# Expert rows added into the output by chained accumulating scatters

### Which function is being tuned?

```python
def reference(x, ctx_2048, L0_xattn_ssm_kernel, L0_xattn_D, L0_ffn_Wr, L0_ffn_Wg, L0_ffn_Wu, L0_ffn_Wd):
    def _L0_ffn_ref(x, Wr, Wg, Wu, Wd):
        probs = jax.nn.softmax(x @ Wr, axis=-1)
        topk_w, topk_idx = jax.lax.top_k(probs, K)
        topk_w = topk_w / jnp.sum(topk_w, axis=-1, keepdims=True)
        output = jnp.zeros_like(x)
        for i in range(E):
            sel = topk_idx == i
            w_i = jnp.sum(topk_w * sel.astype(x.dtype), axis=-1, keepdims=True)
            h = jax.nn.silu(x @ Wg[i]) * (x @ Wu[i])
            e_out = h @ Wd[i]
            output = output + w_i * e_out
        return output
    x = x + _L0_xattn_ref(ctx_2048, ctx_2048, _layernorm(x, axis=-1), L0_xattn_ssm_kernel, L0_xattn_D, 8)
    x = x + _L0_ffn_ref(_layernorm(x, axis=-1), L0_ffn_Wr, L0_ffn_Wg, L0_ffn_Wu, L0_ffn_Wd)
    return x
```

### What does the change do?

The output rows first receive x plus attention, stored as each quarter of `X` is complete. Each scatter adds its 128 rows to the output rows in DRAM, and waits until the scatter before it has landed, because the two choices of a row lie in different blocks. The routing computes the row of the output in place of the row of the choice; padding slots get an index past the end, which the scatter leaves out. The loads, additions and stores after the scatters are gone.

```diff
@@ sync
+            def store_x1(g):
+                sp.wait_ge(s_kept, g + 1)
+                for n in (2 * g, 2 * g + 1):
+                    sp.dma_start(tile_rows(out, n), X[:, n, :]).then_inc(s_x1d, 16)
...
+                if h in (11, 15):
+                    store_x1((h - 11) // 4)
+            store_x1(2)
+            store_x1(3)
...
-            for s in range(4):
-                sp.wait_ge(s_scat[s], 16 * len(range(s, NBLK, 4)))
-            for g, tiles in enumerate(PAIR):
-                sp.dma_start(C[:, tiles, :], y_dt[:, 0, tiles, :]).then_inc(s_yld[g], 16)
-                sp.dma_start(Y2[:, tiles, :], y_dt[:, 1, tiles, :]).then_inc(s_yld[g], 16)
-            for g in range(NG):
-                sp.wait_ge(s_sum, g + 1)
-                sp.dma_start(tile_rows(out, 2 * g), X[:, 2 * g, :]).then_inc(s_out, 16)
-            sp.wait_ge(s_out, 16 * B)
+            sp.wait_ge(s_x1d, 16 * B)
+            sp.wait_ge(s_scat, 16 * NBLK)
@@ gpsimd
                     n = k - 7
                     if n == 0:
                         pool.wait_ge(s_rows, 2)
+                        pool.wait_ge(s_x1d, 16 * B)
+                    else:
+                        pool.wait_ge(s_scat, 16 * n)
                     pool.wait_ge(s_ys, n + 1)
-                    pool.indirect_dma_start(y_d, bass.IndirectOffsetOnAxis(ap=dst_row[:, n:n + 1], axis=0),
-                                            ys[:, n % 4, :], None).then_inc(s_scat[n % 4], 16)
+                    pool.indirect_dma_start(out_rows, bass.IndirectOffsetOnAxis(ap=dst_row[:, n:n + 1], axis=0),
+                                            ys[:, n % 4, :], None, bounds_check=T - 1, oob_is_err=False,
+                                            compute_op=ALU.add).then_inc(s_scat, 16)
@@ scalar
                     if c >= 6:
-                        act.wait_ge(s_scat[s], 16 * (i + (c - 2) // 4))
+                        act.wait_ge(s_scat, 16 * (k - 5))
...
-            for g in range(NG):
-                act.wait_ge(s_sum, g + 1)
-                act.dma_start(tile_rows(out, 2 * g + 1), X[:, 2 * g + 1, :]).then_inc(s_out, 16)
@@ vector, routing
-            n = mark(total(tok_f[:], index_ps[:, 0:2, :].rearrange("p n k -> p k n")))
+            dve.wait_ge(s_const, 22)
+            for j, at in ((3, out_lo), (4, out_hi)):
+                tt(payload[:, :, j, :], at_blk,
+                   at[:].rearrange("p k a b -> p (k a b)").unsqueeze(2).to_broadcast([P, NT, NBLK]),
+                   ALU.mult).then_inc(s_pay, 1)
...
@@ vector, end
-            for c, tiles in enumerate(PAIR):
-                dve.wait_ge(s_yld[c], 2 * 16)
-                step(tt(X[:, tiles, :], X[:, tiles, :], C[:, tiles, :], ALU.add))
-                tt(X[:, tiles, :], X[:, tiles, :], Y2[:, tiles, :], ALU.add).then_inc(s_sum, 1)
@@ tensor, routing
-            for g, first in ((0, 0), (1, B)):
-                for n in range(first, NT):
-                    last = nc.tensor.matmul(count_ps[:, g, :], at_row[:, n, :], at_blk[:, n, :], start=n == first,
-                                            stop=n == NT - 1)
+            pe.wait_ge(s_pay, 4)
+            for n in range(NT):
+                last = nc.tensor.matmul(place_ps.rearrange("p n k -> p (n k)"), at_row[:, n, :],
+                                        payload[:, n, 2:5].rearrange("p n k -> p (n k)"), start=n == 0,
+                                        stop=n == NT - 1)
```

More of the change, by code:

```diff
@@ L65, in xattn_moe_kernel @@
     SNAP = 1.5 * 2 ** 30
+    WHOLE = 1.5 * 2 ** 23
     CLOCK0, CLOCK_C, CLOCK1, CLOCK2 = 6, 4, 6, 4
@@ L78, in xattn_moe_kernel @@
     xn_d = nc.dram_tensor("xn_rows", (T, L), F32, kind="Internal").ap()
-    y_d = nc.dram_tensor("choice_rows", (K * T + NBLK * P, L), F32, kind="Internal").ap()
+    out_rows = out.rearrange("b c l -> (b c) l")
     xn_dt = xn_d.rearrange("(b p) l -> p b l", p=P)
-    y_dt = y_d[0:K * T].rearrange("(c b p) l -> p c b l", p=P, c=K)
     with ExitStack() as stack:
@@ L125, in xattn_moe_kernel @@
         tile_at = sb("tile_at", [P, NT, NBLK], BF16)
-        spare = sb("spare", [P, NBLK])
+        quarter = sb("quarter", [P, 1])
+        out_lo = sb("out_lo", [P, K, B // 2, 2])
+        out_hi = sb("out_hi", [P, K, B // 2, 2])
         stats = sb("stats", [P, B, 6])
@@ L163, in xattn_moe_kernel @@
             "p (n g k) -> p n g k", n=NT, g=3)
-        payload = C[:].rearrange("p b l -> p (b l)")[:, 4 * F:].bitcast(BF16)[:, 0:NT * 3 * NBLK].rearrange(
-            "p (n g k) -> p n g k", n=NT, g=3)
+        payload = C[:].rearrange("p b l -> p (b l)")[:, 4 * F:].bitcast(BF16)[:, 0:NT * 5 * NBLK].rearrange(
+            "p (n g k) -> p n g k", n=NT, g=5)
         at_blk = payload[:, :, 2, :]
@@ L169, in xattn_moe_kernel @@
         row_f = sb("row_f", [P, NBLK])
-        tok_f = sb("tok_f", [P, NBLK])
         empty = sb("empty", [P, NBLK])
@@ L191, in xattn_moe_kernel @@
         qT = Q[:].rearrange("p b l -> p (b l)").rearrange("p (g q c) -> p g q c", g=NG, q=2 * LT)
-        Y2 = oT[:].rearrange("p g q c -> p (g q c)").rearrange("p (b l) -> p b l", l=L)
         X1_bank = [TA, TA, TA, TB]
@@ L199, in xattn_moe_kernel @@
         index_ps = Z1[:, 0, 0:2 * NBLK].rearrange("p (n k) -> p n k", n=2)
-        count_ps = Z1[:, 1, 3 * NBLK:5 * NBLK].rearrange("p (n k) -> p n k", n=2)
+        place_ps = Z1[:, 1, 3 * NBLK:6 * NBLK].rearrange("p (n k) -> p n k", n=3)
         wslot_ps = Z1[:, 1, 0:3 * NBLK].rearrange("p (n k) -> p n k", n=3)
@@ L269, in xattn_moe_kernel @@
         s_ys = sem("s_ys")
[L270 to L273, removed]
+        s_scat = sem("s_scat")
+        s_x1d = sem("s_x1d")
         s_kept = sem("s_kept")
@@ L404, in _ @@
             iota(tile_at[:], [[0, K], [P, B], [0, NBLK]])
-            iota(spare[:], [[P, NBLK]], base=K * T, rows=1)
-            pool.wait_ge(s_const, 12)
+            iota(out_lo[:], [[0, K], [HG * G, B // 2], [0, 2]])
+            iota(out_hi[:], [[0, K], [0, B // 2], [HB * P, 2]], rows=P)
+            pool.wait_ge(s_const, 13)
             nc.gpsimd.affine_select(out=before[:], in_=ones[:], compare_op=ALU.is_gt, fill=0.0, base=0,
@@ L410, in _ @@
             nc.gpsimd.tensor_scalar(iota_bp[:], iota_bp[:], SNAP, None, ALU.add).then_inc(s_const, 1)
+            nc.gpsimd.tensor_scalar(quarter[:], part[:], 1.0 / HB, 0.5 / HB - 0.5, ALU.mult, ALU.add
+                                    ).then_inc(s_const, 1)
+            pool.wait_ge(s_const, 17)
+            nc.gpsimd.tensor_scalar(quarter[:], quarter[:], WHOLE, None, ALU.add).then_inc(s_const, 1)
+            pool.wait_ge(s_const, 18)
+            nc.gpsimd.tensor_scalar(quarter[:], quarter[:], WHOLE, None, ALU.subtract).then_inc(s_const, 1)
+            pool.wait_ge(s_const, 19)
+            nc.gpsimd.tensor_scalar(out_lo[:], out_lo[:], quarter[:, 0:1], None, ALU.add).then_inc(s_const, 1)
+            nc.gpsimd.tensor_scalar(quarter[:], quarter[:], float(HB * P), None, ALU.mult).then_inc(s_const, 1)
+            pool.wait_ge(s_const, 21)
+            nc.gpsimd.tensor_scalar(out_hi[:], out_hi[:], quarter[:, 0:1], None, ALU.subtract).then_inc(s_const, 1)
             w_hi_f = w_hi[:].bitcast(F32)
@@ L666, in _ @@
             dve.wait_ge(s_route, 1)
-            dve.wait_ge(s_const, 15)
+            dve.wait_ge(s_const, 16)
             step(nc.vector.tensor_copy(iota_ps, iota_e[:, 0, :]))
@@ L835, in _ @@
                     blk1[:].unsqueeze(1).to_broadcast([P, NBLK, E]), ALU.is_ge))
-            n = mark(total(owner_f[:], past[:]))
+            step(total(owner_f[:], past[:]))
+            nc.vector.tensor_scalar(owner[:], owner_f[:], float(E - 1), None, ALU.min).then_inc(s_owner, 1)
             dve.wait_ge(s_index, 2)
[L838 to L845, removed]
+            nc.vector.tensor_scalar(empty[:], place_ps[:, 0, :], 0.0, float(2 * T), ALU.is_equal, ALU.mult
+                                    ).then_inc(s_step, 1)
+            steps[0] += 1
+            step(total(row_f[:], place_ps[:, 1:3, :].rearrange("p n k -> p k n")))
             tt(dst_row[:], empty[:], row_f[:], ALU.add).then_inc(s_rows, 1)
@@ L1015, in _ @@
             pe.wait_ge(s_member, 3)
-            pe.wait_ge(s_const, 15)
+            pe.wait_ge(s_const, 16)
             pe.wait_ge(s_kept, 3)
```

### What did one profiled run look like?

How to read it: one execution, slowest core, us unless ns; L and a number is a source line. 1 busy time by engine, 2 the same in 40 slices (tenths; PEclk the granted TensorE clock), 3 DMA queues, 4 the chain that set the end, 5 groups by cost and what they waited for, 6 DMA issues and landing times.

```text
span 165.6 us, 2682 instructions
## 1 busy us (share of the span) xinstructions
PE 126.3 (76%) x663; PEld 90.0 (54%) x664; DVE 104.3 (63%) x282; ACT 72.6 (44%) x166; POOL 98.1 (59%) x97
## 2 busy tenths in 40 slices
PE   4479949999999995230798999999999999970000
PEld 1175624656556653220526888889888888850000
DVE  0673898899999999877983534444445344320362
ACT  2537339884753500036703456455555565450000
POOL 7843857999999990000077567777777764352000
PEclk9999995999999999955559999999999999998555
DMA  3949965184585500005122413223333341112994
GB/s 101 286 77 330 346 176 184 32 218 105 192 221 109 176 0 4 0 0 192 63 60 77 118 42 121 95 99 101 104 112 84 106 111 54 56 63 82 270 308 164
DMA packets 17752, 20.86 MB, mean 126 GB/s; under 512 B 2288, under 2 KB 16144, under 8 KB 17744
## 3 DMA queue, kind: packets, MB, share of 16 engines
q1 hardware_dynamic: 14112, 13.37, 27.7%
q0 software_dynamic: 2400, 6.56, 13.1%
q10 hardware_dynamic: 1232, 0.84, 1.7%
HBM read 15.62 MB, written 5.14 MB: 125 GB/s over the span
## 4 chain that ended last, share of the span: by engine, by line
PE 65%; DVE 15%; DMA 8%; issue 3%; ACT 3%; SPq 1%; ACTq 1%; POOL 1%; POOLq 0%
PE x_banks L1055 7%; PE x_banks L1056 6%; PE x_banks L1057 6%; PE Z L939 6%; PE Z L940 5%; PE Z L941 5%; PE Z L899 3%; DMA oT<-choice_rows 3%; DVE oT L613 3%; PE Z L1055 3%; PE x_banks L906 3%; PE Z L1057 3%; PE Z L1090 3%; PE Z L1056 3%; PE x_banks L1069 3%
## 5 line engine op out<-in xcount | busy, mean ns | idle before, releaser
L434 POOL DMA_INDIRECT terms<-xn_rows,src_tok x23 | 22.9, 995 | 28.2 <-DVE src_tok L613 21.5
L452 POOL DMA_INDIRECT choice_rows<-terms,dst_row x23 | 22.7, 986 | 14.5 <-ACT terms L582 9.6
L416 POOL TENSOR_TENSOR w_lo<-w_raw,w_hi 128x1536 fp32r<-128x1536 f32 x8 | 27.7, 3465 | 3.0 <-ACT w_hi L499 3.0
L610 DVE TENSOR_TENSOR terms<-Z,qx 128x640 f32<-128x640 f32 (+1 forms) x32 | 20.5, 689 | 4.7 <-PE Z L941 4.5
L301 POOL TENSOR_TENSOR kv<-kx 128x640 f32<-128x640 f32 x15 | 18.6, 1262 | 5.5 <-PE Z L941 3.0
L610 DVE TENSOR_TENSOR C<-x_banks,C 128x256 f32<-128x256 f32 x23 | 9.8, 425 | 19.1 <-ACT C L568 19.1
L1055 PE MATMUL x_banks<-w_hi,xh 128*128 x46 | 20.0, 434 | 0.2 <-DVE xl L610 0.2
L613 DVE TENSOR_REDUCE oT<-terms 128x128 f32<-128x1024 f32 x16 | 19.3, 1212 | 0.0
L1057 PE MATMUL x_banks<-w_hi,xl 128*128 x46 | 18.2, 396 | 0.0
L1056 PE MATMUL x_banks<-w_lo,xh 128*128 x46 | 18.2, 395 | 0.0
L610 DVE TENSOR_TENSOR xl<-x_banks,xh 128x256 fp32r<-128x256 f32 x23 | 9.8, 425 | 13.2 <-ACT xh L562 13.2
(11 more groups left out here) (148 smaller groups left out, 247.6 us busy)
## 6 DMA issues: line engine op xcount, KB each, us to landing
toep<-kpad SPq DMA_DIRECT2D x16, 128.0 KB, 4.3
w_raw<-in_L_ffn_Wg SPq DMA_DIRECT2D x8, 256.0 KB, 4.2
w_raw<-in_L_ffn_Wu SPq DMA_DIRECT2D x8, 256.0 KB, 4.4
w_raw<-in_L_ffn_Wd SPq DMA_DIRECT2D x8, 256.0 KB, 4.9
xn_rows<-Q SPq DMA_DIRECT2D x4, 256.0 KB, 2.3
C<-choice_rows SPq DMA_DIRECT2D x4, 256.0 KB, 4.5
oT<-choice_rows SPq DMA_DIRECT2D x4, 256.0 KB, 5.5
C<-in_ctx SPq DMA_DIRECT2D x6, 128.0 KB, 4.5
```

The lines of the kernel that those rows point to most:

```text
L416: nc.gpsimd.tensor_tensor(w_lo[:, e, :], w_raw[:, s, :], w_hi_f[:, e, :], ALU.subtract).then_inc(s_lo, 1)
L434: pool.indirect_dma_start(rows[:, k % 4, :], None, xn_d, bass.IndirectOffsetOnAxis(ap=src_tok[:, k:k + 1], axis=0)).then_inc(s_gath[k % 4] ...
L452: pool.indirect_dma_start(y_d, bass.IndirectOffsetOnAxis(ap=dst_row[:, n:n + 1], axis=0), ys[:, n % 4, :], None).then_inc(s_scat[n % 4], 16)
L610: return nc.vector.tensor_tensor(dst, a, b, op)
```

### What were the times without the change?

| | |
|---|---|
| time, median of 3 runs (lowest to highest) | 167.11 us (166.84 to 167.29) |
| the profiled execution's own time; its span | 167.62 us; 165.6 us |
| mean granted TensorE clock | 0.896 |
| busy: PE, VectorE, ScalarE, GpSimd | 126.3, 104.3, 72.6, 98.1 us |
| first and last scatter issued at | 96.3 and 149.2 us |

### What happened to the run time?

The kernel now needs 20.6% more time.

The changed kernel takes 201.4 us (median of 4 runs, 200.79 to 201.85) against 166.98 us before, a ratio of 1.206 with a 95% interval of 1.202 to 1.211: 34.4 us slower. The prediction said 171.5 us with a range of 160 to 187 us.

The account below looks back on a forecast made before the run. TensorE set the pace before; chained scatters would set it after. First issue 96.5 + 22 x 3.2 + last landing 3.0 + end 0.5 = 170.4 us, less about 0.5 for padding, plus 1.5 outside the span: 171.5 us, range 160 to 187.

Parts of the forecast that it names:

- the pace passes from TensorE to the chain: In the expert stage, spacing becomes landing plus hand-over, about 3.2 us; with four output buffers ScalarE, then TensorE, falls back to it.
- The landing of an accumulating scatter: Each chained scatter lands in the 2.41 us of a plain write plus an estimated 0.6 us for reading and adding.
- The hand-over: Between one scatter's landing and the next scatter's issue: 0.14 us, read from when the next reader's queue moved.
- The saving at the end: After the last landing, eight loads, the additions and the stores go: about 14 us, wholly on the path setting the end.
- The padding: In the expert stage, blocks with no live rows may skip part of the time, about 0.5 us in all.
- The break-even: The spacing between chained scatters at which the change neither gains nor loses time: about 3.0 us.
- The strongest way to the other side: At the scatters, the read adds almost nothing: spacing 2.7 us, most of 14 us saved, 160.5 us; chance of faster 0.36.

### Why was the prediction wrong?

The prediction expected 171.5 us, 4.4 us slower than before; the kernel became 34.4 us slower. The main cause of the slowdown: every accumulating scatter waits until its predecessor has landed, and a link of that chain takes 4.37 us on average, of which 3.8 us in a full block is the scatter itself and 0.8 us the hand-over to the next. Before, blocks followed each other every 2.41 us on average, at TensorE's pace (2.56 us in the middle of the stage and less at its end; the prediction read 2.4 to 2.55 us). 22 x (4.37 - 2.41) = 43 us are added, and only 10.4 us behind the last issue are saved. With the wait for the predecessor taken away, by rows of their own for every choice and without the last sum, the same accumulating scatters ran at the same 3.8 us each, 2.77 us apart, and the kernel took 166.9 us in place of 201.4 us. So of the 43 us the wait makes 35 us; the other 8 us come with GpSimd's longer issue, 1.58 us for 1.0 us, even without it.

**That the pace passes from TensorE to the chain: right.** The prediction said that the spacing becomes landing plus hand-over, and that ScalarE and TensorE fall back to it through the four buffers. TensorE is now busy 33.6 of 45 us in the stage where it was busy 44.1. Its granted clock falls to a mean of 0.84 of full speed between 149 and 180 us, late in the stage. That lies beside the path: in all 22 links the next scatter is issued 0.77 to 0.82 us after the landing of the last, so no link waited for TensorE. (In three late links the trace puts a ScalarE instruction of 0.48 us into that lag, but the lag is no longer there.)

**The landing of an accumulating scatter: too small a size.** The prediction added an estimate of 0.6 us to the 2.41 us of a plain one; no row of the trace before priced the addition. A full one takes 3.8 us, 1.4 us more. With the addition alone left out of the scatters the landing fell back to 2.4 us and the kernel to 175.0 us, so the addition costs 26.4 us in this chain. The estimate counted bytes that are read and moved twice. It left out that the issue on GpSimd grows too, from 1.01 to 1.58 us, and that is 0.57 of the 1.4 us; the other 0.8 us lie behind the issue. The Trainium skill, page "DMA: Bandwidth & Descriptors", section "Anatomy of one DMA — SWDGE (gpsimd) path", gives a DMA issued by GpSimd a fixed cost of about 2.0 us plus its bytes at 436 GB/s, which for 128 KB is an estimate of 2.3 us. The plain scatters agree with 2.4 us. The accumulating ones do not with 3.8 us, and the measurement decides.

**The hand-over: too small, and read from the wrong row.** The hand-over is the time from a landing to the next issue. The prediction took 0.14 us for it, the time in which SyncE's queue went on after the last landing. GpSimd's own rows before show 0.28 us, from the end of the ScalarE instruction that it waited for (143.55 + 0.47 us) to its next issue (144.30 us):

```profile
143.55 0.47 ACT L582 ACTIVATE terms<-Z,w_slot 128x256 f32<-128x256 f32 x1 [0.38 <-PE Z L1057]
...
144.30 0.97 POOL L452 DMA_INDIRECT choice_rows<-terms,dst_row  x1 [1.58 <-ACT terms L582]
```

In the changed kernel it is 0.8 us, because the bound of the index is moved into a register for each scatter, and that move stands behind the wait. With the bound put into its register once, ahead of the stage, the hand-over fell to 0.3 us and the kernel to 190.4 us, 11.0 us less. The prediction added up the first issue, 22 spacings of 3.2 us, the last landing and the end (its terms give 171.4 us, rounded to 171.5). The hand-over alone made this sum short by 22 x (0.80 - 0.14) = 14.5 us of the 30 us missed. The landing made it short by 22 x 0.51 = 11 us: over full, partly filled and empty blocks its mean is 4.37 - 0.80 = 3.57 us, where the sum had 3.2 - 0.14 = 3.06 us. The rest, about 4 us, lies at the two ends and in the padding; the first scatter is issued at 97.5 us where the sum had 96.5 us.

**The saving at the end: right in kind, a little too large.** Loads, additions and stores of 14 us are gone, as said. But 3.2 us still lie between the last landing and the end of the span, where the prediction put 0.5 us; SyncE's queue spends 3.0 us there waiting for a signal of TensorE's queue (`SPq L83 <- PEq L83`), as it does in each variant that ends with a scatter, for 2.9 to 3.0 us. Why that signal comes so late stays open.

**The padding: right in kind, too small.** The prediction took 0.5 us off in all for blocks with no live rows. The last four scatters move 0.00 MB each and land in 2.7 us, not in 3.8, so each saves 1.1 us. Even a scatter that adds no row pays its 1.55 us of issue.

**The break-even: nearly right.** The prediction put it at a spacing of about 3.0 us; with the start and the end as measured it is (165.6 - 97.5 - 5.9) / 22 = 2.83 us. With the chain alone put on the plain scatters of the kernel before the spacing was 2.7 us, and the kernel took 174.6 us, for nothing was saved at the end. An accumulating scatter, at 3.8 us or 3.57 us in the mean, is beyond the break-even with any hand-over; the changed kernel with the register loaded once, at 190.4 us, is still 23 us slower than before.

The strongest way to the other side was that the read of the old rows adds almost nothing. It was far off: the addition costs 26.4 us in the chain, most of the 34.4 us by which the kernel became slower.

That the wait cannot simply be dropped on shared rows is what the Trainium skill states in "DMA: Bandwidth & Descriptors", section "Two DMAs through the same engine are not ordered": only the completion semaphore tells that data has landed, and the engine that issues the dependent DMA has to wait for it. No run here left the wait out on shared rows; the one without the chain gave each choice its own row.

### What carries over to other kernels?

A chain of dependent DMAs costs its landing time plus its hand-over for each link, so compare that sum with the pace of the stage that it stands in before counting the work that it saves: here 3.8 + 0.8 us a link against 2.4 us a block, 22 times. Take the hand-over from the engine that will do the waiting, and look at what the program puts between its wait and its issue: one register move there was worth 11 us. Where additions commute but collide, rows of their own for each addend let the next DMA be issued before the last has landed. The sum is then paid once: here loads, additions and stores of 14 us at the end, against 35 us for waiting in the chain.

### What did the runs show of the hardware?

- An accumulating indirect scatter of 128 rows of 1 KB takes GpSimd 1.58 us to issue and lands 3.8 us after its issue began; the plain one 0.97 to 1.01 us and 2.4 us. With all rows out of bounds the accumulating one still takes 1.55 and 2.7 us.
- The DMA records of the two differ as well. These are a full scatter with the addition, in the changed kernel, and then one without it, in the kernel with the addition left out (packets, MB moved, by size).

```profile
DMA packets 144, 0.13 MB, mean 29 GB/s; under 512 B 16, under 2 KB 144, under 8 KB 144
```

```profile
DMA packets 48, 0.13 MB, mean 41 GB/s; under 512 B 16, under 2 KB 16, under 8 KB 48
```

- The same 0.13 MB goes in three times as many packets, all under 2 KB. The packets may be the reason for the slower flight, but this was not tried by itself.
- A register move of 0.03 us behind a released wait delays GpSimd's next DMA issue by 0.5 us (hand-over 0.8 us with it, 0.3 us without).
- Accumulating scatters into different rows, each issued 1.9 to 3.2 us after the last and before it had landed, take no longer than in the chain: 3.8 us to landing in the median both times.
